# Stack rows five partitions apart, scattered records waited for by VectorE one batch later

### What is the reference?

```python
def reference(...):
    x = L0_attn_x                                   # (8, 512, 128)
    x = x + _L0_attn_ref(_layernorm(x), ...)        # 16 heads of 8: rmsnorm, q, k, v,
                                                    # causal linear attention over Taylor features (1, u, u*u/..),
                                                    # window attention (64 keys back), both @ Wout, + its input
    x = x + _L0_ffn_ref(_layernorm(x), ...)         # softmax gate, top 2 of 8 experts per token,
                                                    # 4 MLPs (gelu) and 4 KANs (rswaf bases), weighted sum
    return x
```

### What was edited?

The 24 stack rows lie on partitions 0, 5, 10, ... 115 instead of 0 to 23, and the shift row on 120 instead of 24. The records that fill `slot_d` at the start are stored by POOL's queue instead of SP's. POOL goes on after it has issued the scatter of a batch's records; VectorE waits for their landing before it writes the records of the next batch, and once more before the expert tables are released.

```diff
@@ -36,7 +36,8 @@
 KR = 3 * DH
-SHIFT_ROW = KR
+SPREAD = 5
+SHIFT_ROW = SPREAD * KR
...
-        LEAD, LEAD_DMA = 1, 16
+        LEAD, LEAD_DMA, SLOTS_LEAD = 1, 16, 128
...
-        PAD_DMAS = 16 * 8
+        PAD_DMAS = 16 * 7
...
+            def stack_rows(first, n):
+
+                return slice(SPREAD * first, SPREAD * (first + n - 1) + 1, SPREAD)
+
             def load_stack(u, s):
 
                 both = 0 if s != 1 else DH
                 hi_again = 2 * DH if s != 1 else 0
-                sp.dma_start(stack[u][s][both:both + 2 * DH, :], hl_d[s].rearrange("a (d h) t -> (a d) (h t)", d=DH)
+                sp.dma_start(stack[u][s][stack_rows(both, 2 * DH), :], hl_d[s].rearrange("a (d h) t -> (a d) (h t)", d=DH)
                              ).then_inc(stack_loaded[u], 16)
-                sp.dma_start(stack[u][s][hi_again:hi_again + DH, :], hl_d[s, 0].rearrange("(d h) t -> d (h t)", d=DH)
+                sp.dma_start(stack[u][s][stack_rows(hi_again, DH), :], hl_d[s, 0].rearrange("(d h) t -> d (h t)", d=DH)
                              ).then_inc(stack_loaded[u], 16)
...
             sp.wait_ge(pads_ready, 2)
-            sp.dma_start(slot_d.rearrange("(p s) w -> p (s w)", p=P), pad_rec).then_inc(pads_stored, 16)
...
-            pool.sem_inc(slots_done, LEAD)
...
+            pool.wait_ge(pads_ready, 2)
+            pool.dma_start(slot_d.rearrange("(p s) w -> p (s w)", p=P), pad_rec).then_inc(slots_stored, SLOTS_LEAD)
...
                                     rec[:, t, c, :], None).then_inc(slots_stored, 16)
-                        pool.wait_ge(slots_stored, batch_no(b, 128, 128))
-                        pool.sem_inc(slots_done, 1)
...
             act.wait_ge(pads_stored, PAD_DMAS)
+            act.wait_ge(slots_stored, SLOTS_LEAD)
...
             dve.wait_ge(pads_stored, PAD_DMAS)
+            dve.wait_ge(slots_stored, SLOTS_LEAD)
...
                         logit = slot(job)[:, 0, 0:NT * E].rearrange("p (t e) -> p t e", e=E)
-                        dve.wait_ge(slots_done, batch_no(b, 1, LEAD))
                         dve.tensor_copy(lg[:, 0], logit).then_inc(freed[job % SLOTS], 1)
...
                         dve.wait_ge(exp_ready, batch_no(b, 1, 1))
+                        dve.wait_ge(slots_stored, batch_no(b, 128, SLOTS_LEAD))
                         w = rec[:].bitcast(F32)
...
-            dve.wait_ge(slots_done, LEAD + B)
+            dve.wait_ge(slots_stored, SLOTS_LEAD + 128 * B)
             dve.sem_inc(table_ready, 1)
```

More of the change, by code:

```diff
@@ L286, in transformer_kernel @@
         slots_stored = sem("slots_stored")
-        slots_done = sem("slots_done")
         pads_ready = sem("pads_ready")
```

### What did one profiled run look like?

How to read it: one execution, slowest core, us unless ns; L and a number is a source line. 1 busy time by engine, 2 the same in 40 slices (tenths; PEclk the granted TensorE clock), 3 DMA queues, 4 the chain that set the end, 5 groups by cost and what they waited for, 6 DMA issues and landing times.

```text
span 1128.0 us, 23752 instructions
## 1 busy us (share of the span) xinstructions
PE 859.2 (76%) x8106; PEld 665.6 (59%) x8107; DVE 521.7 (46%) x2114; ACT 550.9 (49%) x744; POOL 507.7 (45%) x647
## 2 busy tenths in 40 slices
PE   3089697988979789797970577776998888996980
PEld 1056465666756556565650345555887776985780
DVE  5162553637355363644523011113756757585440
ACT  1266374656646465564630242223656666574440
POOL 7041242635244263433343778865545645463222
PEclk9589899999989899898985798888899998998895
DMA  2804215070521607043100454555133333143113
GB/s 48 95 1 63 21 58 53 11 101 2 89 22 59 54 1 105 7 86 26 31 15 15 99 90 82 85 91 142 54 92 94 97 97 92 25 122 77 24 13 90
DMA packets 91135, 68.50 MB, mean 61 GB/s; under 512 B 42892, under 2 KB 83274, under 8 KB 89098
## 3 DMA queue, kind: packets, MB, share of 16 engines
q1 hardware_dynamic: 74154, 55.36, 25.1%
q0 software_dynamic: 16832, 11.09, 7.1%
HBM read 46.86 MB, written 21.37 MB: 60 GB/s over the span
## 4 chain that ended last, share of the span: by engine, by line
PE 33%; DMA 17%; POOL 16%; issue 14%; DVE 8%; ACT 6%; SPq 3%; POOLq 0%; DVEq 0%; another core or an unknown queue 0%; ACTq 0%
DMA stack<-zeros 10%; PE pv L1614 8%; PE ring L1587 6%; POOL acc_d L728 5%; PE pv L1427 3%; POOL stack L718 3%; DVE masked L1030 2%; PE ring L1349 2%; DMA hl_d<-lo 2%; PE ring L1369 2%; DMA acc_d<-stack,srec 2%; ACT Pb L827 2%; PE pv L1550 1%; PE ring L1458 1%; ACT Pb L843 1%
## 5 line engine op out<-in xcount | busy, mean ns | idle before, releaser
L1030 DVE CUSTOM_DVE_ANT_0 masked<-ring,mask_max 128x192 bf16<-128x192 f32 (+1 forms) x512 | 142.0, 337 | 124.2 <-PE ring L1349 120.0
L728 POOL DMA_INDIRECT acc_d<-stack,srec x84 | 135.2, 1610 | 110.6 <-DVE stack L1217 76.9
L1228 DVE SCALAR_TENSOR_TENSOR stack<-stack 128x512 f32<-128x512 f32 x240 | 156.8, 690 | 42.9 <-ACT stack L904 29.3
L904 ACT ACTIVATE stack<-ring,kprm 128x512 f32<-128x512 f32 x160 | 110.7, 796 | 97.2 <-DVE stack L1228 96.5
L669 POOL TENSOR_SCALAR_AFFINE_SELECT Pb<-Pb 128x1024 f32<-128x1024 f32 x64 | 68.8, 1092 | 197.7 <-ACT Pb L827 118.1
L1614 PE MATMUL pv<-stack 128*128 128x128 f32 x1120 | 135.4, 284 | 14.4 <-issue 7.2
L1614 PEld LDWEIGHTS pv<-stack 128*128 128x128 f32 x1120 | 132.4, 199 | 18.1 <-issue 9.8
L1587 PE MATMUL ring<-stack 128*128 128x256 f32 x560 | 133.5, 402 | 3.0 <-DVE stack L1228 2.6
L833 ACT ACTIVATE Pb<-ring 128x768 f32<-128x768 f32 x128 | 101.3, 812 | 59.9 <-PE ring L1378 59.5
L1349 PE MATMUL ring<-stack 128*128 128x192 f16 (+1 forms) x512 | 66.8, 261 | 80.1 <-DMA stack<-zeros 37.6
L1587 PEld LDWEIGHTS ring<-stack 128*128 128x128 f32 x560 | 112.6, 203 | 25.5 <-DVE stack L1228 4.4
(11 more groups left out here) (204 smaller groups left out, 1278.1 us busy)
## 6 DMA issues: line engine op xcount, KB each, us to landing
stack<-L_ffn_kan_sl_W SPq DMA_DIRECT2D x20, 1024.0 KB, 5.1
stack<-hl_d SPq DMA_DIRECT2D x24, 256.0 KB
Pb<-L_ffn_mlp_W SPq DMA_DIRECT2D x22, 256.0 KB, 2.7
stack<-hl_d SPq DMA_DIRECT2D x24, 128.0 KB
hl_d<-hi SPq DMA_DIRECT2D x7, 384.0 KB, 2.9
hl_d<-lo SPq DMA_DIRECT2D x7, 384.0 KB, 3.7
xb<-L_attn_x SPq DMA_DIRECT2D x9, 256.0 KB, 19.2
acc_d<-res SPq DMA_DIRECT2D x8, 256.0 KB, 2.6
```

Source lines behind the costliest of these rows:

```text
L728: pool.indirect_dma_start(acc_d, bass.IndirectOffsetOnAxis(ap=srec[:, kind, u, q, 0:1], axis=0), src[:, u % 2, q, :], None, compute_op=ALU ...
L904: act.activation(sig[z][:, g % SIGS, :], src, ACT.Sigmoid, bias=bias, scale=scale).then_inc(k_sig[z], 1)
L1030: red = dve.tensor_tensor_reduce(masked[:, (NT * n + c) % SLOTS, hh, k0:WQ], slot(job)[:, hh // 2, WQ * (hh % 2) + k0:WQ * (hh % 2 + 1)], ...
L1228: dve.scalar_tensor_tensor(basis[z][:, g % G, :], s_, -1.0, s_, ALU.add, ALU.mult).then_inc(k_bas[z], 1)
```

### How fast was the old version?

| | |
|---|---|
| median of 3 runs (lowest, highest) | 1128.88 us (1125.24, 1135.92) |
| profiled execution: time, span | 1129.76 us, 1128.0 us |
| attention and routing, first matmul on a stack to the last records landed | about 58 to 615 us of the span |
| busy: PE, DVE, ACT, POOL | 76%, 46%, 49%, 45% of the span |
| chain that ended last: DMA to the stacks (`stack<-zeros`) | 10% |
| granted TensorE clock, mean | 0.897 of full speed |

### What did the forecast say?

Between batches TensorE was taken to be bound by the reload of the stacks. From 1128.9 us, 42 us at batch changes and 8 us at the start gave 1079 us, 8 times in 10 between 1056 and 1102.

### What happened to the run time?

The edit saved 4.4% of the run time.

The kernel after takes 1081.33 us (median, 1076.05 to 1094.93) where the kernel before, run beside it, takes 1131.23 us (1125.24 to 1135.92): a ratio of 0.9555, 95% interval 0.9523 to 0.9587. The profiled execution of after took 1087.71 us, with a span of 1085.9 us at a mean granted clock of 0.902. The ratio leaves out the longest of the ten runs after, 1094.93 us, which counts as a slow one.

The account below looks back on a forecast made before the run.

Parts of the forecast that it names:

- Packed rows make the load slow: Stack reload between batches: the narrow strip of partitions written likely slows it; spread rows load in 8 to 10 us, not 18.
- the strongest rival named: Stack load bound by reading 16 KB rows, slot fill delaying the first batch: 1144 us; slower in all 0.02.
- 3.6 times as slow: Stack reload against the stores of hi and lo just before, per busy engine: 69 GB/s at 0.87, 122 at 0.43.
- TensorE's stand at the change of batches: Between batches: a load shorter by 7 us or more removes nearly all of 37.6 + 4.9 = about 42 us.
- The 4.9 us in the sum: TensorE's standstill inside the last products in one change of batches, 4.86 us, added to the 37.6 us.
- A quicker first load: Kernel start: TensorE waits 31.3 us for a transfer queued behind the first load; about 8 us should come back.
- feared to delay the first batch by 15 us: Kernel start, part of the 1144 us case: the slot fill moved to POOL's queue delays the first batch about 15 us.
- POOL's wait of 51.9 us for its records: POOL at four batches, waiting for its records to land; given 0 us of gain.
- the jam of the packed load: Reason for giving POOL's 51.9 us wait 0 us: most of it is itself the jam of the stack load.
- The other reason: Reason for giving POOL's wait 0 us: TensorE does not stand still for the masked tiles behind it.
- The expert stage stays: Expert stage: expected to stay as it is, with no term in the sum.

### Why was the prediction right, and where it was off?

The main cause is the spread of the stack rows: spread alone the kernel took 1080.82 us (ratio to the kernel before 0.9515, 0.9458 to 0.9572), and with everything but the spread 1137.1 us (ratio 1.0005, 0.9963 to 1.0046). The whole change took 1081.33 us against a forecast of 1079 us and 1131.23 us before. The mechanism was the one forecast; that the sum came out within 3 us is in part luck, as two of its terms were off in opposite directions.

1. *Packed rows make the load slow; spread rows load in 8 to 10 us instead of some 18.* Right. A load of 1.18 MB into spread rows, with nothing behind it in its queue, had landed 9.1 us after its first issue (in the kernel that loads the stacks twice); the packed load, with a row of zeros and the 256 KB of `xb` issued behind it, took 18.4 to 19.6 us from its first issue to TensorE's first use of it. That the load is bound by reading rows of 16 KB, wherever they are written, was the strongest rival named: it falls, as the spread alone leaves the queue's 74154 packets and 55.36 MB as they were and changes only where they are written; they then took 18.2% of 16 engines' span instead of 25.1%. The load was called 3.6 times as slow as the stores of hi and lo, per busy DMA engine, from a stretch that also holds the start of the load, 292 to 302 us; the stores alone, 297 to 300 us, moved 259 GB/s at a share of 0.75, which makes it 4.4 times. Rows two partitions apart, reaching over 47 partitions instead of 116, already took only about 11 us for the load and the 256 KB behind it, against 8.5 us five apart: so the time is not in proportion to the reach over the partitions. It fell with the distance of the rows, 18.4 to 19.6, about 11 and about 8.5 us for rows one, two and five apart. Whether the distance or the reach counts was not separated, and why near rows are slow is not shown.

2. *TensorE's stand at the change of batches is worth about 42 us.* The mechanism was right. Its wait for the stacks, 37.6 us before, is no longer in the list of waits, and it comes back (41.3 us) with the packed rows and everything else changed. It is the end of the load that counts: with spread rows loaded twice, so that the load ended late again, TensorE waited 93.1 us and the kernel took 1166.38 us. The term itself was somewhat too large: from the first product on a stack to the load of the first expert records the trace before has 57.9 to 617.8 us and the trace after 44.0 to 566.2 us, 37.7 us less. Two things that were not in the sum act against each other. The stand also cost clock: after it the granted clock was 0.50 (121 to 123 us and 320 to 322 us), and eight products took 1.06 us instead of 0.61. So batches without a stall are up to 7 us shorter than before (59.1 to 61.4 against 65.5 to 66.7 us), where the wait was 5.4 us on average. And three stalls on a queue that the profile doesn't know, 10.9 us in all, now stand in the chain (1.6 us before). With the spread alone there are four, 12.4 us, and with everything but the spread three, 6.2 us. Each of the three begins while POOL issues the scatter of the records or within 2 us of it; what they are stays open, and the long wait before may have covered them. The 4.9 us in the sum were one stop of TensorE inside the last products, which the profile puts to no wait; the trace after has none like it, but its cause is open too.

3. *A quicker first load gives about 8 us at the start.* Too small: the first product on a stack moved from 57.9 to 44.0 us, 13.9 us. The first load and the stores behind it are issued on one queue, and SP's issue of the bias stores fell from 10.98 to 2.12 us for two of them, so that the ones row behind them was issued at 37.7 us instead of 48.0. This too is the spread: the first product comes at 43.9 us with the spread alone, and at 56.1 us with everything but the spread. The slot fill on POOL's queue, feared to delay the first batch by 15 us, did not delay it.

4. *POOL's wait of 51.9 us for its records is worth 0 us.* Right in the price, wrong in a reason given. I held most of it to be the jam of the packed load, but with spread rows and the old waits POOL still waited 48.6 us, up to 11.3 us a batch. Taken out with the rows still packed, the wait gained nothing (1137.1 us): POOL's wait for ScalarE grew from 118.1 to 191.2 us in its place. With the rows spread it gained nothing that the runs can tell either (ratios of 0.9555 with all of the change and 0.9515 with the spread alone, intervals overlapping). The other reason, that TensorE does not stand still for POOL's masked tiles, is not shown for the spread rows: there two of these waits, 19.9 us, stood in the chain that ended last. Why taking them out gained nothing stays open.

5. *The expert stage stays.* So far as can be told: from the first expert records to the end the trace before has 510.2 us, the trace after 519.7 us, and with the spread alone it is 512.8 us. The 9.5 us of the trace after belong to an execution that took 1087.71 us where the median is 1081.33 us, which would account for 6.4 us of them.

The two misses in size, 42 for 37.7 us and 8 for 13.9 us, nearly cancel: 50 us were forecast and 49.9 us measured between the medians. That close a match is luck; the 37.7 us themselves are a gain of up to 48 us (seven changes of batch at 6.9 us, an estimate from the shorter batches without a stall) less the stalls.

### What carries over to other kernels?

A DMA that fills few neighbouring partitions can be bound by where it writes, as here (69 GB/s at a DMA share of 0.87 packed, 171 GB/s at 0.65 spread): compare its GB/s and its DMA share with those of a transfer over all partitions, and spread the rows if the matmul reads all 128 partitions in any case.
What a shorter load is worth is read from the wait of the engine that needs it, with the clock that the engine lost in that wait on top; the length of another engine's wait is no price: POOL's 51.9 us were worth nothing here.

### What had not been expected

A load into spread rows was slower beside the scatter of 8 x 128 small records: where the stacks were loaded twice, the second load took 9.2 us without the scatter and 15.2 to 22.8 us with it. In the kernel after, the scatter begins some 6 us after the load is issued, when most of its traffic is over. This was seen in one kernel's two kinds of batches, not isolated, and it did not hold for the packed load: that took 19.2 us without the scatter and 18.4 to 19.6 us with it.

Transfers to rows five apart cost the queue more to issue, kernel before and kernel after:

```profile
300.22 0.32 SPq L406 DMA_DIRECT2D stack<-hl_d  x1
300.58 0.32 SPq L408 DMA_DIRECT2D stack<-hl_d  x1
```

```profile
273.14 0.51 SPq L410 DMA_DIRECT2D stack<-hl_d  x1
273.69 0.66 SPq L412 DMA_DIRECT2D stack<-hl_d  x1
```

The six of a load go out in 3.7 us instead of 2.2 us (273.14 to 276.82, 300.22 to 302.37 us), which is small beside the 10 us or so that the load saves.
